# The second feed-forward product of a two-layer transformer moved to the following step, with new task orders on three engines

### What does this kernel compute?

```python
qkv = shift_token(x) @ wqkv                  # 256 -> 3 * 512, 8 heads of 64
q, k = rotary_xpos(l2norm(q) * qs, l2norm(k) * ksc)
o = local_attention(q, k, v)                 # windows of 128, look back one window
x = x + o @ wo
h = layernorm(shift_token(x)) * lg + lb
a, g = split(h @ w1 + b1)                    # 256 -> 2 * 682
x = x + (a * gelu(g)) @ w2 + b2              # 682 -> 256
```

### What does the change do?

The second feed-forward product (`down`) of a pair of tiles is computed in the even step that follows, by a seventh stage `g`, and its bias and residual adds on DVE go with it. TensorE's list becomes, in odd steps, project, transposed weights, transposed norm, half of the values, five of six units of the first product, transposed heads, the last unit, the rest of the values; in even steps, project, transposed weights, transposed norm, second product, transposed heads, values. In both, scores, input transposes, output product and shift follow. In even steps ACT copies all four banks of transposed weights (DVE copied two of them), ACT and DVE treat the transposed heads ahead of the last unit, and DVE does the masks of the first half of the heads ahead of the low part of the input. All hardware loops of these stages and of the attention before are written out. TensorE in full, and the core of DVE (the nested functions hold the same work as before):

```diff
-    for b in range(B):
-        step(0, b)
-    with eng.Fori(1, TB) as i:
-        for b in range(B):
-            step(i, b)
-    for n in range(NT, NT + lag):
+    for n in range(NT + lag):
         step(n // B, n % B)
...
+            f, g = Step(i, s, 5), Step(i, s, 6)
             f.live = f.live and s % 2 == 1
+            g.live = g.live and s % 2 == 0
+            step(*(Step(i, s, k) for k in range(5)), f, g)
...
+                def down():
+                    pe.wait_ge(s_hid, FC * g.w + FC)
+                    wait(pe, s_he, min(h.n, STEPS_TF))
+                    wait(pe, s_oe, min(q.n, STEPS_TF))
+                    for t in range(2):
+                        for k, n in enumerate(units):
+                            mm = pe.matmul(psE[:, t * D:(t + 1) * D], hid[0:n, k, t * P:(t + 1) * P], tf.w2[0:n, k, :],
+                                           start=(k == 0), stop=(k == FC - 1))
+                    mm.then_inc(s_w2, 1)
...
+                if a.live:
+                    project()
+                if q.live:
+                    transpose_weights()
+                if r.live:
+                    transpose_normed()
+                if f.live:
+                    if q.live:
+                        values(q, (0, 1))
+                    pe.wait_ge(s_nte, f.n + 2)
+                    for k in range(FC - 1):
+                        up(k)
+                    if a.live:
+                        transpose_heads()
+                    up(FC - 1)
+                    if q.live:
+                        values(q, (2, 3)).then_inc(s_av, 1)
+                else:
+                    if g.live:
+                        down()
+                    if a.live:
+                        transpose_heads()
+                    if q.live:
+                        if g.live:
+                            pe.wait_ge(s_yf, g.w + 1)
+                        if h.live:
+                            pe.wait_ge(s_he, h.n)
+                        values(q, (0, 1))
+                        values(q, (2, 3)).then_inc(s_av, 1)
+                if a.live:
+                    scores()
+                if h.live:
+                    transpose_input()
+                if q.live:
+                    output()
+                    shift()
...
                 if q.live:
                     weights(0)
+                    if not f.live:
+                        weights(1)
...
+                if a.live:
+                    heads()
+                if f.live:
+                    gate(FC - 1)
...
+                    for k in range(FC - 1):
+                        hidden(k)
+                if g.live:
+                    both = pairs(tf.y[:])[:, :, g.lw, :]
+                    dve.wait_ge(s_w2, g.w + 1)
+                    dve.tensor_tensor(yf[:], psE[:].rearrange("p (b c) -> p b c", b=B),
+                                      tf.b2[:, g.layer, None, :].to_broadcast([P, B, D]), ALU.add).then_inc(s_yf, 1)
...
+                if f.live:
+                    hidden(FC - 1)
+                if q.live:
+                    dve.wait_ge(s_oh, q.n + 1)
+                    wait(dve, s_wo, q.n)
+                    dve.tensor_tensor(oTl[:].rearrange("p c k -> p (c k)"), psE[:, :],
+                                      oT[:].rearrange("p c k -> p (c k)"), ALU.subtract).then_inc(s_oe, 1)
+                if a.live:
+                    masked(0)
...
+                if g.live:
+                    dve.wait_ge(s_yf, g.w + 1)
+                    dve.tensor_tensor(both, yf[:], xm[:, g.s:g.s + 2, :], ALU.add).then_inc(s_yo, 1)
                 if q.live:
                     dve.wait_ge(s_wo, q.n + 1)
                     wait(dve, s_sh, q.n - 1)
                     dve.tensor_tensor(xm[:, q.s, :], tf.y[:, q.tile, :], psA[:, 2, D:2 * D],
                                       ALU.add).then_inc(s_xm, 1)
...
+                    masked(1)
```

More of the change, by code:

```diff
@@ L1771, with __init__ @@
 class Step:
-    def __init__(self, i, s, k, layer):
+    def __init__(self, i, s, k):
         self.n = UN * i + s - k
@@ L1781, in __init__ @@
         self.live = not self.static or 0 <= self.n < STEPS_TF
-        self.layer = self.n // NT if self.static else layer
+        self.layer = self.n // NT
         self.lw = self.w - self.layer * TB
@@ L1788, in stages, with body @@
 def stages(eng, step, hooks):
-    def body(i, layer):
+    def body(i):
         for s in range(UN):
-            if isinstance(i, int) and UN * i + s in hooks:
+            if UN * i + s in hooks:
                 hooks[UN * i + s]()
-            f = Step(i, s, 5, layer)
+            f, g = Step(i, s, 5), Step(i, s, 6)
             f.live = f.live and s % 2 == 1
[L1797 to L1806, removed]
+            g.live = g.live and s % 2 == 0
+            step(*(Step(i, s, k) for k in range(5)), f, g)
+    for i in range(DEPTH * NT // UN + 2):
+        body(i)
 STEPS_TF = DEPTH * NT
@@ L1892, in transformer @@
         s_pt = c.sem("pt")
-        s_pta = c.sem("pta")
-        s_ptd = c.sem("ptd")
+        s_pte = c.sem("pte")
+        s_pto = c.sem("pto")
         s_av = c.sem("av")
@@ L1996, in clear, with step @@
                 pool.memset(xm[:, 2:UN, P:D], 0.0).then_inc(s_zk, 1)
-            def step(h, a, p, q, r, f):
+            def step(h, a, p, q, r, f, g):
                 if h.live:
@@ L2060, in values @@
                 for cc in chunks:
-                    pe.wait_ge(s_pta if cc % 2 == 0 else s_ptd, 2 * q.n + cc // 2 + 1)
+                    pe.wait_ge(s_pte if cc % 2 == 0 else s_pto, 2 * q.n + cc // 2 + 1)
                     for slot in range(2):
@@ L2068, in values, with step, project @@
                 return mm
-            def step(h, a, p, q, r, f):
-                if a.live:
+            def step(h, a, p, q, r, f, g):
+                def project():
                     pe.wait_ge(s_he, a.n + 1)
@@ L2082, in step, with transpose_weights @@
                         mm.then_inc(s_qkv, 1)
-                if q.live:
-                    if not q.static or q.n + 1 < STEPS_TF:
+                def transpose_weights():
+                    if q.n + 1 < STEPS_TF:
                         pe.wait_ge(s_m1, 2 * q.n + 4)
@@ L2093, in step, with transpose_normed @@
                         mm.then_inc(s_pt, 1)
-                if r.live:
+                def transpose_normed():
                     pe.wait_ge(s_hn, r.n + 1)
@@ L2100, in step @@
                     mm.then_inc(s_nt, 1)
[L2101 to L2125, removed]
@@ new lines, in up @@
+                def up(k):
+                    n = units[k]
+                    if k < 4 and q.live:
+                        pe.wait_ge(s_pte if k % 2 == 0 else s_pto, 2 * q.n + k // 2 + 1)
+                    if k >= 4:
+                        pe.wait_ge(s_hid, FC * f.w + k - 3)
+                    for half_ in range(2):
+                        c0 = half_ * HID + k * P
+                        mm = split_product(pe, psS[0:n, k % 4, half_ * 2 * P:(half_ + 1) * 2 * P], [
+                            (weight("w1", slice(0, P), kk, slice(c0, c0 + n)),
+                             (hnT[:, kk].rearrange("p t n -> p (t n)"),
+                              hnTl[:, kk].rearrange("p t n -> p (t n)"))) for kk in range(KC)])
+                    mm.then_inc(s_w1, 1)
@@ L2127, in step, with transpose_heads @@
+                def transpose_heads():
                     pe.wait_ge(s_sq, 2 * a.n + 2)
@@ L2135, in step, with transpose_input @@
                         mm.then_inc(s_qkt, 1)
-                if h.live:
+                def transpose_input():
                     pe.wait_ge(s_y1, h.n + 1)
@@ L2145, in step, with output @@
                     mm.then_inc(s_h, 1)
-                if q.live:
+                def output():
                     pe.wait_ge(s_oe, q.n + 1)
@@ L2153, in step, with scores @@
                     mm.then_inc(s_wo, 1)
[L2154 to L2163, removed]
+                def scores():
                     pe.wait_ge(s_qke, 2 * a.n + 2)
@@ L2167, in step @@
                     elif q.live:
-                        pe.wait_ge(s_pta, 2 * q.n + 2)
-                        pe.wait_ge(s_ptd, 2 * q.n + 2)
+                        pe.wait_ge(s_pte, 2 * q.n + 2)
+                        pe.wait_ge(s_pto, 2 * q.n + 2)
                     for cc in range(IC):
@@ L2177, in step, with shift @@
                         mm.then_inc(s_s, 1)
-                if q.live:
+                def shift():
                     pe.wait_ge(s_xm, q.n + 1)
@@ L2206, in weights @@
                     act.activation(pT[:, 2 * u:2 * u + 2].rearrange("p h s k -> p (h s k)"), psS[:, u, :],
-                                   ACT.Identity).then_inc(s_pta, 1)
+                                   ACT.Identity).then_inc(s_pte if u % 2 == 0 else s_pto, 1)
                 def exps(t, lo, hi):
@@ L2229, in feed, with gate, heads @@
                     act.activation(hnT[:, :, r.b, :], hnf[:], ACT.Identity).then_inc(s_nh, 1)
```

(76 more changed lines are left out.)

### Where does the old version spend its time?

One profiled execution on the slowest core, in us unless ns is written; L12 is line 12 of the kernel. 1 busy time (PEld: TensorE's weight loads), 2 busy tenths in 40 slices (PEclk: granted clock), 3 DMA queues, 4 the chain that ended last, 5 costly groups with the idle time before them and its releaser, 6 DMA issues. The chain is left out here.

```text
span 2076.2 us, 36421 instructions
## 1 busy us (share of the span) xinstructions
PE 1679.8 (81%) x10798; PEld 1272.0 (61%) x10799; DVE 1216.3 (59%) x3339; ACT 859.3 (41%) x2031; POOL 904.9 (44%) x918
## 2 busy tenths in 40 slices
PE   4899769799999999326089967888888888888875
PEld 2677525577777776212067745777776777777764
DVE  5577569333333333486867757666667666666662
ACT  1566422233333333102055535555555455554541
POOL 4233314577777777222021145544444445444430
PEclk8999889899999999758599978999999999999998
DMA  2233310366666466540020030000002010000001
GB/s 72 94 126 126 114 54 6 120 218 200 213 203 194 150 204 192 216 173 0 2 84 0 0 93 1 2 1 0 0 0 81 21 69 1 1 1 1 0 1 41
DMA packets 84926, 159.86 MB, mean 77 GB/s; under 512 B 19372, under 2 KB 61408, under 8 KB 81760
## 3 DMA queue, kind: packets, MB, share of 16 engines
q1 hardware_dynamic: 66016, 103.69, 15.3%
q0 software_dynamic: 18816, 55.07, 8.1%
HBM read 115.81 MB, written 42.81 MB: 76 GB/s over the span
## 5 line engine op out<-in xcount | busy, mean ns | idle before, releaser
L1567 PE MATMUL ex_psG<-ex_wgu,ex_xT 128*128 x672 | 244.1, 486 | 0.3 <-issue 0.2
L2213 ACT ACTIVATE tf_pm<-tf_pm,tl_nb,tl_rqk 128x256 f32<-128x256 f32 x256 | 150.6, 591 | 192.6 <-DVE tl_nb L2429 192.6
L1610 DVE TENSOR_TENSOR ex_hd<-ex_sg,ex_psG 128x176 f32<-128x176 f32 x168 | 56.8, 338 | 281.3 <-ACT ex_sg L1597 281.3
L1540 POOL DMA_INDIRECT moe_outs<-ex_yo,ex_idxs x168 | 165.9, 987 | 90.3 <-issue 53.6
L1534 POOL DMA_INDIRECT ex_xg<-moe_rows,ex_idxb x168 | 163.2, 971 | 51.8 <-issue 44.5
L1573 PE MATMUL ex_psD<-ex_wd,ex_hT 128*128 x672 | 172.5, 379 | 0.6 <-ACT ex_hT L1592 0.6
L1573 PEld LDWEIGHTS ex_psD<-ex_wd,ex_hT 128*128 128x128 f32 x672 | 127.6, 190 | 44.8 <-issue 0.8
L1567 PEld LDWEIGHTS ex_psG<-ex_wgu,ex_xT 128*128 128x128 f32 x672 | 114.3, 190 | 64.1 <-issue 14.4
L2015 POOL TENSOR_TENSOR tl_rl<-tl_mv,tf_eps 128x1 f32<-128x1 f32 x32 | 6.5, 204 | 335.1 <-DVE tl_mv L2444 335.1
L810 ACT ACTIVATE ad_pT<-ad_psT 128x512 f32<-128x512 f32 x160 | 92.2, 596 | 122.2 <-PE ad_psT L733 122.2
L1587 ACT ACTIVATE ex_xT<-ex_psX 128x256 f32<-128x256 f32 x168 | 64.4, 383 | 140.8 <-PE ex_psX L1554 138.6
(11 more groups left out here) (363 smaller groups left out, 4738.1 us busy)
## 6 DMA issues: line engine op xcount, KB each, us to landing
ex_wgu<-L_ffn_guT SPq DMA_DIRECT2D x64, 352.0 KB
co_a<-moe_outs SPq DMA_DIRECT2D x16, 1024.0 KB
ex_wd<-L_ffn_dT SPq DMA_DIRECT2D x64, 176.0 KB
ad_raw<-tf_split SPq DMA_DIRECT2D x16, 426.5 KB
tfw_hi<-ad_high SPq DMA_DIRECT2D x16, 426.5 KB, 2.5
tfw_lo<-ad_low SPq DMA_DIRECT2D x16, 426.5 KB, 2.9
ea_wqkv_hi<-tfw_hi SPq DMA_DIRECT2D x2, 1536.0 KB, 6.8
ea_wqkv_lo<-tfw_lo SPq DMA_DIRECT2D x2, 1536.0 KB, 9.2
```

The source lines that it names most:

```text
L1540: pool.indirect_dma_start(out=dp.outs, out_offset=bass.IndirectOffsetOnAxis(ap=idxs[:, u.s:u.s + 1], axis=0), in_=yo[:, u.s, :], in_offset ...
L1567: mm = pe.matmul(psG[:, a.par, 0:2 * EI], xT[:, a.par, k, :], wgu[:, bass.ds(expert_a % RING, 1), k, :], start=(k == 0), stop=(k == KC - 1))
L2213: ins = act.activation(pm[:, t.s % 2, s, :], pm[:, t.s % 2, s, :], ACT.Exp, bias=nb[:, s:s + 1], scale=rqk[:, t.s % 2, HEADS + s:HEADS + s ...
```

### How fast was the old version?

| | |
|---|---|
| median of 3 runs | 2081.99 us (2078.6 to 2082.59) |
| profiled execution | 2077.98 us, span 2076.2 us |
| PE busy | 1679.8 us (81%) |
| DVE busy | 1216.3 us (59%) |
| ACT busy | 859.3 us (41%) |
| POOL busy | 904.9 us (44%) |
| PE busy from 1700 to 1800 us (transformer) | 89.05 of 100 us, granted clock 0.98 |
| DVE busy in the same stretch | 68.42 of 100 us |
| ACT busy in the same stretch | 53.80 of 100 us |

### Did it help?

Faster: a run takes 3.6% less time than it did.

The kernel after took 2006.29 us (median; 2004.23 to 2007.71) beside 2082.29 us for the kernel before: ratio 0.9637, 95% interval 0.962 to 0.9654, so 76 us faster. The forecast was 2048 us, in a range of 2028 to 2070.

A forecast was written before the change was run, and what follows sets the result against it. TensorE was taken to bound the transformer; about 42 us of removed waits less about 13 to 15 for the added shift wait gave some 28 us, 34 us with smaller waits, hence 2048 us, range 2028 to 2070.

The forecast's parts named there:

- The main cause: Even steps, value product's wait for transposed weights: second feed-forward product moved ahead of it removes about 22 us.
- Writing out the loops should bring nothing, since the waits name no loop.: Hardware loops written out: no gain expected, as no listed wait names a loop.
- The one in odd steps stays, as the order there is the same.: Odd steps, value product's wait for transposed weights, 1.5 us per step: expected to remain.
- The wait of the input transposes for the low part of the attention output goes.: TensorE's input transposes: 19.5 us in 25 waits should go, since scores now stand ahead of them.
- The added wait of the shift product, 10 to 25 us.: Shift product directly after output product: 0.3 to 0.9 us TensorE idle per step while DVE does masks and adds.
- The way to the other side: DVE's masks ahead of residual add delay shift, layer norm, rotation over 1.6 us per step: about 2092 us; slower 0.10.

### Why was the prediction wrong?

The forecast was 2048 us, in a range of 2028 to 2070; the time was 2006 us, 22 us under the low end. The direction was right, and so was the main cause, a long product laid over a wait. Its worth was set far too low, and two further gains, the written-out loops and the wait of the odd steps, were counted as nothing.

- **The main cause.** The 5.9 us second product now runs between the transposes of the weights and the value product of the even steps. With only this move, on top of written-out loops, the kernel went from 2053.4 to 2014.1 us: 39 of the 76 us. The forecast counted about 22 us for it, only the wait of the value product for the transposed weights. That wait did fall by 20.2 us (41.2 to 21.0). What the sum left out is the rest of the step: waits for the attention output's low part fell from 24.3 to 14.5 us, those for the norm's input from 6.9 to 1.7, others went, and a new one of 11.7 us for the bias add came in. In all TensorE stood still 34.3 us less, and the transformer part became 37.4 us shorter. That the helpers come level with TensorE under the 6 us of cover is how this is read; the fall of the waits is what was measured.
- **"Writing out the loops should bring nothing, since the waits name no loop."** This step was wrong. With only the loops of the transformer written out, the old kernel fell from 2079.4 to 2053.4 us. The list of TensorE's waits names the last releaser, ACT's square; behind it DVE stood still for 3.2 to 3.4 us at each of three jumps back, with no releaser. (The 5% of "issue" in the chain that ended last is something else: it was still 5% with these loops written out.) Idle TensorE fell by 10.2 us, and 37.8 us fewer ran at the lower of its two clock levels, 1.2 and 2.4 GHz. Half of that, since the lower level is half of the upper one, is 18.9 us; the two add to 29 us, where the part became 27.8 us shorter. From its branch to its next record DVE took 2.8 to 3.1 us at these jumps, against 0.1 us at the loop exits, and during each of these pauses one transfer of 8 KB of instructions ran. The Trainium skill, page "Runtime: NRT & Kernel Launch", section "Instruction fetch mechanics", says that a taken branch to a target outside the small instruction window forces a fetch before execution goes on. The pauses of DVE and the transfers in them agree with that. That the fetch is the cause is not shown: the trace does not name the engine that a transfer is for, and ACT, GpSimd and TensorE went on after at most 0.3 us at the same jumps.
- **"The one in odd steps stays, as the order there is the same."** Wrong for the kernel after: in a steady pair the odd value wait is 0.16 us where it was 1.4 to 1.5. TensorE's order up to that product is the same there, but the releaser is DVE, and in the step before half of its masks, 1.6 us, now run ahead of the residual add, so that less is left for it behind the add. With these masks put back behind it the wait returned (1.44 us) and the kernel took 2035.4 us, 29 us more. With only the second product moved, the odd wait was still 1.40 us. The early mask is what makes the rest of the new orders pay. Without it a steady pair of steps takes 44.5 us, just as with the moved product alone (43.4 us with it), and the kernel is slower than with the moved product alone (2035.4 against 2014.1 us): about 5 us of that are due to the attention loops, and the rest lies in the first steps of the transformer, 118.9 against 103.8 us.
- **The wait of the input transposes for the low part of the attention output goes.** Right: it was 19.5 us and is out of the list. The new list has the scores between the two; that move was not tried alone.
- **The added wait of the shift product, 10 to 25 us.** Right, 22.7 us in 32 waits, though the sum took only 13 to 15 of it. The reason given, DVE's masks ahead of the residual add, was only a small part: with these masks behind the add the wait still was 18.9 us, the bare way over the residual add.
- **The way to the other side: the masks ahead of the residual add delay shift, layer norm and rotation by over 1.6 us in each of 30 steps, about 2092 us.** It did not come: these masks cost the shift 3.8 us in all and saved 29 us. Its sum is loose, too: 30 times 1.6 us on top of the forecast's 2048 us gives 2096.
- **What was not forecast at all:** the attention blocks, whose loops were written out as well, became slower. With their loops put back, the transformer started 4.8 us sooner and the kernel took 1998.9 us. With them written out, the two blocks took 1.8 and 3.1 us longer from the first score product to the last, and TensorE's waits for ACT's copy of the transposed attention weights rose from 4.2 to 8.1 us in the first block and from 4.5 to 8.3 us in the second. Why that copy comes late is open.

By the length of the transformer part, from its first input transpose to the end of the span, the sum is 27.8 us for the loops, 37.4 us for the moved product and 13.0 us for the other orders with the early mask, 78.2 us, less a start that is 7.9 us later: 70.3 us of the profiled spans. The 13.0 us were not split further. The split depends on the order in which the parts are undone: with loops put back into the new orders (two jumps back, where the kernel before has three), the kernel lost only 3.4 us by this part and 9 us by the ratios, instead of 26.

### What carries over to other kernels?

When one engine runs a fixed list and waits for helpers at several places, try the longest independent work just ahead of the first of them, and count not that one wait but all that follow in the step. Look at what the helper does in the step before its late result: moving 1.6 us of its list ahead of a residual add, for which this made TensorE wait only 3.8 us more in all, removed a wait of 1.4 us in every second step. Where an engine idles with no releaser just behind a loop's branch, try the loop written out, alone and for each loop by itself, since it brought 26 us in one stage and cost 5 us in others.

### What was not expected of the hardware?

- A jump back of a hardware loop held DVE for 2.8 to 3.1 us from its branch to its next record in four of five cases (0.4 us in one), while ACT and GpSimd went on after at most 0.3 us and TensorE after 0.1 us or less, in the same loops. In the four slow cases a transfer of 8 KB of instructions started 1.0 to 1.3 us after DVE's branch; around the fast one, from 5 us before to 5 us after, there was none.
- Granted clock: TensorE fell from 2.4 to 1.2 GHz for 6.8 us (1391.9 to 1398.7 us in the kernel before), after a wait of 2.81 us and in the middle of one of 1.68 us, with no wait over 1.7 us in the 30 us ahead of these. At a jump back in the new orders, with one wait of 1.16 us, it stayed at 2.4 GHz. So a wait was paid for twice: between 1300 us and the last 40 us, 47.8 us ran at the lower clock in the kernel before and 10.2 us with its loops written out. The Trainium skill, page "TensorE: Matmul & The Clock Gate", section "HAM oscillation — how this bites in real kernels", counts half of the time at the lower clock as lost. The sum for the written-out loops above (10.2 and 18.9 us for 27.8 measured) agrees with that within 1.3 us.
